# A pipelined delta-rule attention loop: key transposes, Gram products, mixing and row norms in another order

### What is the reference?

```python
q, k, v = (silu(causal_conv4(x @ W)) for W in (W_q, W_k, W_v))     # 4 heads x 64
q, k = l2norm(q), l2norm(k);  kb = k * beta;  vb = v * beta
att = inverse of the unit lower-triangular matrix of kb @ k.T, in chunks of 32
u, w = att @ vb, att @ kb
for each chunk:                                                    # the scan
    u_adj = u_i - w_i @ S
    o_i   = q_i @ S + local_i @ u_adj
    S     = S + k_i.T @ u_adj
fir_s, fir_l = causal_conv(v, 3 taps), causal_conv(v, 31 taps)
hid = gelu(concat([x, fir_s, fir_l, delta_out]) @ W_fuse1 + b)     # gate
p   = softmax / sigmoid of (hid @ W_fuse2 + b)
o   = rmsnorm(p0 * fir_s + p1 * fir_l + p2 * delta_out + p3 * v) @ W_o
```

### What was edited?

The queues are reordered, with the same operations on the same data. On TensorE the key and query transposes and the Gram products come in another order, and each Gram call is split in two, for keys on banks 2 and 3 and for queries on banks 4 and 5, with separate waits. On VectorE the mixing products of tiles 2 and 3 come ahead of the q convolution, the sums of squares of keys come earlier, the FIR taps are portioned otherwise (33 instead of 36 in the join half), and the row norms stand at the end of the scan. On ScalarE the silu of q comes ahead of the last projections' taps, and the key copies come between the copies of half matrices. On GpSimd the first power of the output norm stands between two mixing steps. Cut to its core:

```diff
@@ -560,35 +560,34 @@
                     mix_sum(e, 1)
                 if b is not None:
                     conv(b, 3)
-                rest_of(3)
+                if e is not None:
+                    mix(e, 2)
+                    mix(e, 3)
                 if b is not None:
                     conv(b, 0)
                     betas(b)
                 if e is not None:
-                    mix(e, 2)
-                    mix(e, 3)
                     o_sums(e, 0)
-                rest_of(3)
+                rest_of(4)
                 if e is not None:
                     mix_sum(e, 2)
                     mix_sum(e, 3)
                 if b is not None:
                     conv(b, 5)
+                    kq_sums(b, 0)
                 if e is not None:
                     o_norm(e, 0)
                     o_sums(e, 1)
+                if b is not None:
+                    kq_sums(b, 1)
                 rest_of(5)
-                if b is not None:
-                    kq_sums(b, 0)
                 if e is not None:
                     o_norm(e, 1)
-                rest_of(2)
-                if b is not None:
-                    kq_sums(b, 1)
-                rest_of(10)
+                rest_of(6)
                 if b is not None:
                     scales(b)
                     masked_loc(b, 0)
+                rest_of(4)
                 if e is not None:
                     add_out(e, 0)
                 rest_of(6)
@@ -599,7 +598,7 @@
                     masked_loc(b, 1)
                 if b is not None and b + 1 < B:
                     norm_stats(b + 1)
-                rest_of(7)
+                rest_of(8)
 
             def main(b, d, e, nxt):
                 k = [0]
@@ -611,20 +610,18 @@
 
                 if d is not None:
                     scan(d, 0)
+                    fir(d, FIR_EARLY + 33, FIR_EARLY + 36)
+                    scan(d, 1)
+                    fir(d, FIR_EARLY + 36, FIR_EARLY + 42)
+                    scan(d, 2)
+                    fir(d, FIR_EARLY + 42, NFIR)
+                if e is not None:
+                    route_rows(e)
+                if d is not None:
+                    scan(d, 3)
                 if nxt is not None:
                     norm_rows(nxt)
-                if e is not None:
-                    route_rows(e)
-                if d is not None:
-                    fir(d, FIR_EARLY + 36, FIR_EARLY + 38)
-                    scan(d, 1)
-                    fir(d, FIR_EARLY + 38, FIR_EARLY + 43)
-                    scan(d, 2)
-                    fir(d, FIR_EARLY + 43, NFIR)
-                more(4)
-                if d is not None:
-                    scan(d, 3)
-                more(FIR_EARLY - 4)
+                more(FIR_EARLY)
                 if e is not None:
                     route_scores(e)
 
@@ -705,8 +702,8 @@
                     conv(b, 1)
                 if e is not None:
                     mixb_of(e, 2)
+                    o_pow(e, 0)
                     mixb_of(e, 3)
-                    o_pow(e, 0)
                 if b is not None:
                     conv(b, 4)
                 if e is not None:
@@ -842,30 +839,31 @@
                 if d is not None:
                     t32_out(d)
                 if b is not None:
+                    silu(b, 3)
+                if e is not None:
+                    out_squares(e, 0)
+                if b is not None:
+                    silu(b, 0)
+                    silu(b, 1)
                     tap3(b, 4)
                     tap3(b, 5)
-                    silu(b, 3)
-                if d is not None:
-                    half_out(d, t11_ps, T11, t11_ready)
-                if e is not None:
-                    out_squares(e, 0)
-                if b is not None:
-                    silu(b, 0)
-                    silu(b, 1)
-                if d is not None:
-                    half_out(d, z64_ps, Z64, z64_ready)
-                if e is not None:
-                    out_squares(e, 1)
-                if b is not None:
                     kq_out(b, 0)
                     kq_out(b, 1)
+                if d is not None:
+                    half_out(d, t11_ps, T11, t11_ready)
+                if b is not None:
+                    kq_out(b, 2)
+                    kq_out(b, 3)
+                if d is not None:
+                    half_out(d, z64_ps, Z64, z64_ready)
+                if e is not None:
+                    out_squares(e, 1)
+                if b is not None:
                     silu(b, 4)
                     silu(b, 5)
                 if d is not None:
                     half_out(d, t64_ps, TT[0:64, :, 64:128], t64_ready)
                 if b is not None:
-                    kq_out(b, 2)
-                    kq_out(b, 3)
                     v_out(b, 0, e)
                     v_out(b, 1, e)
                 if d is not None:
@@ -1017,23 +1015,24 @@
                                                   v_ch[b % 2][:, c, (2 * j + t) * P:(2 * j + t + 1) * P], eye)
                 ins.then_inc(v_ps, 1)
 
-            def gram(b, p):
+            def gram(b, p, bk):
 
                 if p == 0:
-                    pe.wait_ge(k_ready, b * 4 + 4)
-                    pe.wait_ge(sq_ready, b * 4 + 4)
+                    pe.wait_ge(k_ready, b * 4 + bk)
+                    pe.wait_ge(sq_ready, b * 4 + bk)
+                elif bk == 2:
+                    pe.wait_ge(Y_ready, b * 4 + 2)
                 else:
-                    pe.wait_ge(Y_ready, b * 4 + 2)
                     pe.wait_ge(loc_ready, b * 4 + 2)
-                for bk, other in ((2, k_ch), (4, q_ch[b % 2])):
-                    for t in (2 * p, 2 * p + 1):
-                        for hb in range(DB):
-                            for a in range(2):
-                                r = slice(64 * a, 64 * a + 64)
-                                at = (t % 2) * 2 * P + hb * P
-                                ins = mm(ps[:, bk + a, at:at + P], k_ch[r, hb, t * P:(t + 1) * P], other[r, hb, t * P:(t + 1) * P],
-                                         start=True, stop=True)
-                    ins.then_inc(gl_ps, 1)
+                other = k_ch if bk == 2 else q_ch[b % 2]
+                for t in (2 * p, 2 * p + 1):
+                    for hb in range(DB):
+                        for a in range(2):
+                            r = slice(64 * a, 64 * a + 64)
+                            at = (t % 2) * 2 * P + hb * P
+                            ins = mm(ps[:, bk + a, at:at + P], k_ch[r, hb, t * P:(t + 1) * P], other[r, hb, t * P:(t + 1) * P],
+                                     start=True, stop=True)
+                ins.then_inc(gl_ps, 1)
 
             def u_w(d, t):
 
@@ -1165,24 +1164,26 @@
                 if b is not None:
                     project(b, 4, e)
                     project(b, 5, e)
-                if d is not None:
-                    t11(d)
                 if b is not None:
                     pe.wait_ge(silu_done, b * 6 + 4)
                     kq_T(b, 0)
                     kq_T(b, 1)
                 if d is not None:
-                    z64(d)
+                    t11(d)
                 if b is not None:
                     kq_T(b, 2)
                     kq_T(b, 3)
+                if d is not None:
+                    z64(d)
+                if b is not None:
+                    gram(b, 0, 2)
                 if d is not None:
                     t64(d)
                 if b is not None:
                     pe.wait_ge(silu_done, b * 6 + 6)
                     v_T(b, 0)
                     v_T(b, 1)
-                    gram(b, 0)
+                    gram(b, 0, 4)
                 if d is not None:
                     u_w(d, 0)
                     u_w(d, 1)
@@ -1195,6 +1196,8 @@
                 if e is not None:
                     out_mm(e, 0)
                     out_mm(e, 1)
+                if b is not None:
+                    gram(b, 1, 2)
                 if d is not None:
                     u_w(d, 2)
                     u_w(d, 3)
@@ -1202,7 +1205,7 @@
                     out_T(e, 2, b)
                     out_T(e, 3, b)
                 if b is not None:
-                    gram(b, 1)
+                    gram(b, 1, 4)
                 if e is not None:
                     out_mm(e, 2)
                     out_mm(e, 3)
@@ -1214,16 +1217,17 @@
                 if d is not None:
                     if d == 0:
                         pe.wait_ge(gate_w_in, 16)
-                    if b is not None:
-                        pe.wait_ge(loc_ready, b * 4 + 4)
-                        pe.wait_ge(Y_ready, b * 4 + 4)
                     if e is not None:
                         pe.wait_ge(x1_ready, e * 4 + 4)
                     pe.wait_ge(wT_ready, d * 4 + 4)
                     scan_out(d, 0)
+                    if b is not None:
+                        pe.wait_ge(Y_ready, b * 4 + 4)
```

(29 more changed lines are left out.)

### What does the profiler show before the change?

How to read it: one execution, slowest core, us unless ns; L and a number is a source line. 1 busy time by engine, 2 the same in 40 slices (tenths; PEclk the granted TensorE clock), 3 DMA queues, 4 the chain that set the end, 5 groups by cost and what they waited for, 6 DMA issues and landing times. The chain is left out here.

```text
span 2076.8 us, 22850 instructions
## 1 busy us (share of the span) xinstructions
PE 1740.7 (84%) x8588; PEld 1174.7 (57%) x8588; DVE 1005.0 (48%) x2206; ACT 546.5 (26%) x1180; POOL 754.0 (36%) x948
## 2 busy tenths in 40 slices
PE   4268988797888889798727999999995899999997
PEld 2245665666565566657423666666664455555554
DVE  3437787878778687779471111111101344444332
ACT  3141523425152432512222111111111222221221
POOL 1645656374745547472202333333322111111100
PEclk9658889797978979797867999999998999999999
DMA  3010111110101111020032333223312000000000
GB/s 100 16 21 16 21 46 22 26 41 1 49 18 46 21 36 22 3 54 32 0 132 81 81 82 81 61 43 74 78 18 43 1 21 21 21 21 21 1 11 21
DMA packets 108318, 77.99 MB, mean 38 GB/s; under 512 B 57384, under 2 KB 101424, under 8 KB 108208
## 3 DMA queue, kind: packets, MB, share of 16 engines
q1 hardware_dynamic: 95920, 59.74, 10.1%
q0 software_dynamic: 12288, 16.79, 4.7%
HBM read 51.34 MB, written 25.17 MB: 37 GB/s over the span
## 5 line engine op out<-in xcount | busy, mean ns | idle before, releaser
L383 DVE SCALAR_TENSOR_TENSOR a_firT<-a_v_ch,a_fir_lw,a_firT 128x511 f32<-128x511 f32 (+14 forms) x480 | 358.3, 811 | 0.0
L1515 DVE TENSOR_SCALAR ex_y<-ps,gT 128x256 f32<-128x256 f32 x64 | 31.0, 484 | 409.5 <-PE ps L1470 409.5
L1470 PE MATMUL ps<-ex_w,ex_hT 128*128 128x256 f32 x1024 | 223.5, 379 | 0.0
L1459 PE MATMUL ps<-ex_xT,ex_w 128*128 128x512 f32 x512 | 222.5, 595 | 0.0
L1470 PEld LDWEIGHTS ps<-ex_w,ex_hT 128*128 128x128 f32 x1024 | 194.0, 190 | 29.5 <-issue 3.8
L1425 POOL DMA_INDIRECT acc_dram<-ex_y,idxT x64 | 100.0, 1562 | 294.5 <-DVE ex_y L1515 294.5
L1497 ACT ACTIVATE ex_hT<-ps 128x512 f32<-128x512 f32 x128 | 76.4, 597 | 368.7 <-PE ps L1459 368.7
L1459 PEld LDWEIGHTS ps<-ex_xT,ex_w 128*128 128x128 f32 x512 | 97.9, 191 | 119.9 <-issue 119.5
L685 POOL TENSOR_TENSOR a_prod<-a_Yp,a_spare 128x126 f32<-128x126 f32 (+22 forms) x248 | 139.7, 563 | 29.3 <-DMA a_Yp<-y_dram 9.8
L1077 PE MATMUL ps<-a_firT,a_w_f 128*128 128x512 f32 x256 | 133.5, 647 | 18.0 <-DVE a_firT L383 18.0
L687 POOL TENSOR_TENSOR a_spare<-a_spare,a_prod 128x126 f32<-128x126 f32 (+22 forms) x248 | 121.5, 490 | 19.4
(11 more groups left out here) (275 smaller groups left out, 3037.7 us busy)
## 6 DMA issues: line engine op xcount, KB each, us to landing
ex_w<-in_L_ffn_w SPq DMA_DIRECT2D x16, 1024.0 KB, 8.6
a_xa<-in_L_attn_hidden_states SPq DMA_DIRECT2D x8, 512.0 KB, 4.0
a_xr<-in_L_attn_hidden_states SPq DMA_DIRECT2D x8, 512.0 KB, 4.7
a_Yp<-y_dram SPq DMA_DIRECT2D x16, 256.0 KB, 3.8
acc_dram<-a_xr SPq DMA_DIRECT2D x8, 512.0 KB, 4.4
xn_dram<-a_gxn SPq DMA_DIRECT2D x8, 512.0 KB, 3.2
l_xw<-acc_dram SPq DMA_DIRECT2D x8, 512.0 KB, 3.9
out<-l_xw SPq DMA_DIRECT2D x8, 512.0 KB, 2.9
```

The lines of the kernel that those rows point to most:

```text
L383: nc.vector.scalar_tensor_tensor(out[:, kind, c, s:], v, w[:, c, n - 1 - s:n - s], out[:, kind, c, s:], ALU.mult, ALU.add).then_inc(fir_st ...
L1459: ins = nc.tensor.matmul(ps[:, n % 4, :], w1[j][:, c, f * P:(f + 1) * P], xT[j][:, c, half * 512:(half + 1) * 512], start=c == 0, stop=c = ...
L1470: ins = nc.tensor.matmul(dn_slot(n), hT[half][:, f, (n % 4) * CAP:(n % 4 + 1) * CAP], w2[j][:, f, :], start=f == 0, stop=f == FB - 1)
```

### What were the times without the change?

| | before |
|---|---|
| median of 3 runs | 2073.58 us (2069.28 to 2075.36) |
| profiled execution: time / span | 2078.61 us / 2076.8 us |
| granted TensorE clock, mean | 0.885 |
| PE matmul busy | 1740.7 us (84%) |
| VectorE busy | 1005.0 us (48%) |
| ScalarE busy | 546.5 us (26%) |
| GpSimd busy | 754.0 us (36%) |
| window 521 to 638 us, one iteration long: PE, DVE, ACT, POOL busy | 99.49, 92.56, 41.18, 67.82 of 117 us |
| granted clock in that window | 0.83 |

### What happened to the run time?

The kernel now needs 3.2% less time.

| | before | after |
|---|---|---|
| median | 2074.07 us (4 runs, 2069.28 to 2075.36) | 2009.07 us (4 runs, 2008.6 to 2011.13) |
| ratio, with its 95% interval | | 0.9683 (0.9661 to 0.9706) |
| span of the profiled execution | 2076.8 us | 2006.8 us |
| one full iteration, transposes of x to the next ones | 119.48 us | 109.24 us |
| in it: PE, DVE busy | 101.94, 92.60 us | 94.41, 90.06 us |

The kernel is 65 us faster, and by the last row the whole gain (70 us in the profiled pair) is made in the first attention. The forecast was 2037 us, and the measured time lies only 1 us inside the lower end of its range, 2008 us. A full iteration is 10.2 us shorter, where the forecast had 6. The six full iterations, from the transposes of the third sequence (219.37 us before, 206.09 after) to the first product behind the sixth of them (934.66 and 860.73), account for 61 of the 70 us.

What follows compares the result with a forecast made beforehand. PE, busiest in the first stage, was taken to lose time to operand waits: 8.3 us plus up to 1.8 recovered, about 4 given back, net about 6 in six iterations, 36 us. Forecast 2037 us, between 2008 and 2066.

Steps and rivals of the forecast that it cites:

- TensorE is the busiest engine and its waits are what to count: First stage, about 1,020 us: PE is busiest but idles at fixed places for operands made late by other engines' queue order.
- The waits for the mixing product, the silu of q and the key copies (8.3 us) go: Before v projection, key transposes and Gram products: PE's waits of 2.29, 3.46 and 2.53 us go, 8.3 us in all.
- Up to 1.8 us come back at the v projection, since no wait stands ahead of it: v projection took 5.38 us against 3.60 for the same work earlier; without the wait ahead, some of 1.8 us returns.
- About 4 us are given back, part of it in the scan: Each iteration: merge steps behind key copies, tile norms awaiting squares, three more FIR taps (1.2 us each) in the scan.
- The mask's wait moves to the first scan result, since VectorE reaches the mask little sooner: At the scan: PE's 2.91 us wait for the mask moves to the first scan result, as DVE arrives little sooner.
- Six iterations: First stage's loop, about 119 us with all parts alive in six iterations: net about 6 us each, 36 us, 1.7%.
- The rival, in which ScalarE's late key copies cost two waits of 4 us: ACT holds key copies for tiles 2 and 3; with FIR wait doubled, ends near 2085 us; chance of slower 0.07.

### Why was the prediction right in direction and half in size?

The main cause of the 65 us is that VectorE gets past its first sums of squares 8.8 us earlier in each iteration, and all that waits for VectorE behind them comes earlier too. Before the change it stood idle there for 7.95 us, because ScalarE took the squares behind the taps of the v projection, and TensorE could start that projection only when VectorE had mixed tile 2, behind a convolution and three filter taps. The change mixes first and squares first, and the idle time is 1.93 us. With only these moves of the join's front made in the kernel before, it took 2021.5 us against 2079.8 on the same chip, 58 us less. With the two squares alone moved back in the changed kernel it took 2041 us against 2071.5 for the kernel before, so that about half of the gain was lost. With the two squares alone moved forward in the kernel before, it took 2058 us against 2079.8, 22 us less.

Point by point:

- **TensorE is the busiest engine and its waits are what to count.** This step failed, and with it the sum. TensorE was the busiest, at 101.9 of 119.5 us, but VectorE's queue set the pace at 92.6 us busy: behind 7.95 us of idle time ahead of its first sums it ran nearly without a gap up to the scan. The forecast never looked at this idle time. Filling two of TensorE's pauses with unread matmuls raised the granted clock of the stretch with the transposes and first Gram products from 0.51 to 0.92 and left the iteration at 119.3 us; the kernel was even 0.3% slower (ratio 1.0031, 1.0017 to 1.0045).
- **The waits for the mixing product, the silu of q and the key copies (8.3 us) go.** All three were gone from those places in the changed kernel. But TensorE's idle time fell by only 2.7 us, from 17.5 to 14.8, as waits of 1.84, 2.75 and 4.98 us stand elsewhere, where there had been 1.97 and 2.91. With only the front changed, TensorE waited even 5.23 us before the Gram products and the kernel was still 58 us faster.
- **Up to 1.8 us come back at the v projection, since no wait stands ahead of it.** This step failed: it took 6.59 us instead of 5.38. Its slow start does not need a wait ahead of it. Over 552.46 to 556.00 us, its first part, the granted clock was 0.50 (1.2 GHz), though between 541.35 and 552.46 us TensorE had stood idle for only 0.99 us, ahead of its products of 32x32. Faster rows came elsewhere, and TensorE's busy time fell by 7.5 us an iteration. With unread matmuls in two of its pauses the kernel before ran its transposes and merge steps behind the first of them at 0.90 instead of 0.52. The Trainium skill, "TensorE: Matmul & The Clock Gate", section "Part 1: The HAM clock gate", says that a gate sets the array's clock by how busy it has been of late. By that the stretch behind a filled pause should run at the high clock, and the trace agrees with those 0.90 against 0.52. That the kernel gains from it does not follow, and it did not.
- **About 4 us are given back, part of it in the scan.** New waits did appear where they were named: for the half matrix 1.84 us, for squares on VectorE 1.54 us, at the scan's first result 4.98 us, and 3.13 instead of 2.34 us for the FIR. As a deduction from 10 us the term was wrong, because those waits lie where time had been won first: TensorE reached the scan 14.9 us earlier in its iteration (54.5 instead of 69.4 us) and gave 4.7 us of that back by the end. The net was 10.2 us and not 6. The FIR taps moved into the scan took 0.65 to 0.85 us each there and not 1.2. With the scan's old VectorE order put back into the changed kernel it took 2004.6 us (ratio 0.9653, 0.9622 to 0.9683), so that the new scan order neither gave nor cost anything that can be told apart.
- **The mask's wait moves to the first scan result, since VectorE reaches the mask little sooner.** The wait did move there, 4.98 us, but the reason was wrong: VectorE began the second set of masks 12.6 us sooner in its iteration (55.5 instead of 68.1 us). That earlier arrival is what the sum left out.
- **Six iterations.** They hold most of it: in the profiled pair, 70 us apart, the six full iterations are 61 us shorter (715.3 and 654.6 us), the start of the pipeline is 13 us shorter and what stands behind them 4 us longer.
- **The rival, in which ScalarE's late key copies cost two waits of 4 us.** The copies did wait, but the half matrix was late by 1.84 us only in the iteration shown and by 3.0 us at most. The 2085 us given for it do not follow from its own terms: two waits of 4 us and 2.3 us for the FIR, taken off a net of 6 in each of six iterations, lead to about 2100. It is real, though: with the first squares late again in the changed kernel this wait was 7.1 us at its longest.

What is not settled: how the 11 to 17 us between the front alone (ratio 0.9734) and the full change (0.9683, or 0.9653 without the scan's order) divide over the split Gram products, TensorE's order and the earlier key sums. No run took them apart. Nor did any take the front's own moves apart beyond the squares, which alone gave 22 of the 58 us. And no run had VectorE early with TensorE's clock low, so that it is not shown how much of the gain would be left without the 7.5 us of TensorE's busy time that went with the higher clock; shown is that the clock without an earlier VectorE gave none.

### What carries over to other kernels?

When several engines are near 80% busy, look in each queue for its longest idle time with a long unbroken run behind it; here it was that idle time, and not the waits of the busiest engine, that a reorder had to close. Put a short operation that another engine's long run waits for ahead of long ones in its queue, here 0.7 us of squares in each iteration, worth 22 to 34 us over the kernel. A reorder that takes a wait from one engine is worth only what reaches the next iteration's start, so compare the same landmark's distance in two traces, not sums of waits.

### What did the hardware show?

The clock of TensorE could be held up by unread matmuls: behind the first group of them the granted clock was 0.90 instead of 0.52, and two transposes took 0.38 us instead of 0.63 at most. It gained nothing, since what stood behind waited for data, and the kernel took 0.3% longer.

VectorE's times changed with what GpSimd did. The same three filter taps took 3.72 us at 590.65 in a stretch where GpSimd added the taps of q (busy from 591.19 to 595.48 us), and 2.04 us at 606.91, mostly while GpSimd took its power of eight columns. The Trainium skill, "Perfetto Trace Analysis", section "Optimizing Scalar/DVE Operations", says that the two share a read port; the trace is in line with that, with 1.24 us against 0.68 for one tap, though no run changed this alone. VectorE's busy time in an iteration fell by 2.5 us with the same instructions, and a part of that may come from other pairings with GpSimd; no run isolated it.
